# Roundings of two units in eight moved from GpSimd to VectorE in a cross-attention kernel

## The chip, the cores and the metric

The kernel runs on all 8 cores of one Trainium2 chip. Each core does one of the 8 batch entries, with the same program and the same weights; the cores exchange nothing. The metric is the device time of the slowest core, in microseconds (us).

## The reference

For each batch entry the reference computes, in float32:

```
h   = layernorm(x)                                  # x: 128 x 512
a   = rmsnorm(h) * ln_weight
q,k,v = a @ Wq.T, ctx @ Wk.T, ctx @ Wv.T            # 32 heads of 128: 128 x 4096 each
s   = q k^T + position_bias, masked, softmax        # per head 128 x 128
x   = x + h + (s v) @ Wout.T
z   = layernorm(x)
out = x + best-of-8 routed rank-16 update of z      # router weights, A, Bw
```

Nearly all bytes are the four weight matrices, 4096 x 512 float32 each, 8 MB each. Every core reads them all.

## The kernel before

**Split products.** TensorE multiplies float32 data in a rounded form (fp32r). To keep float32's accuracy the kernel splits each operand into a `high` part, the rounded value, and a `low` part, what rounding lost, and adds three products: high x high, high x low and low x high. Every block of weights therefore needs two passes before TensorE can use it: a **rounding**, raw to `high`, which one engine does as a copy into an fp32r tile, and a **subtraction**, `low` = raw - high (line 451 on VectorE, 281 on GpSimd).

**Units.** Weights come in units, `(w, g, b, n)`: the matrix `w` (k, q, v or o), the group `g` of 4 heads (0 to 7), the first block `b` of four and the number `n` of blocks in the unit. A block is 128 partitions x 512 floats. The first twelve units (k, q, v of group 0) and four of the last (o of group 6) hold one block (256 KB); the other 56 hold two (512 KB, 128 x 1024). There are 72 units, numbered `m` in the order in which TensorE uses them. From group 1 on a group has eight: k, k, q, q, v, v, o, o, where the two o units belong to the group before.

**Order of work.** `step_order()` (line 50) writes one list of steps, `STEPS`. All engines walk through the same list, each doing its own part of a step, and meet through semaphores. A middle group is k1, `norm` of the group before, k2, q1, q2, `turn_p` of the group before, `turn_k`, v1, `heads` of the group before, `turn_q`, v2, o1, `scores`, o2.

- SyncE issues all loads in one queue. The raw weights have 14 slots; unit m is loaded into slot m % 14 once the low part of unit m - 14 is done. `load_bias` (line 241) loads a group's bias behind that group's first v unit.
- ScalarE rounds most units (line 331), moves every PSUM result that is not a low part, and does the exponentials (line 359). It rounds `HIGHS_AHEAD` units ahead of TensorE: 3, 4, then 5 from unit 32 on.
- VectorE makes the low parts (line 451) `LOWS_AHEAD` units ahead: 2, 3 from unit 8, 4 from unit 28. In `shift_scores` (462) it adds masked bias and scores and takes the row maximum; in `norm_probs` (468, 470, 472) it divides the exponentials by their sums; `low_heads` (477) makes the low part of the heads' output.
- GpSimd rounds 18 units (line 290): in each group the second v unit and the second o unit, by `POOL_HIGHS`, and units 5, 9 and 13. Fifteen of them are 128 x 1024 and three 128 x 512. It walks the list with `highs_at`, so up to 5 units ahead. It also adds bias and mask, `masked_bias(g)` (line 275) at the group's first v step, makes the low parts of units 2 and 6, and sums the router's weights (318 to 321).
- TensorE does the products of a unit in `project` (612 to 614) or `output` (624, 625, 628), which wait for the unit's low part. Line 628 needs `heads_low`; `turn_p` (695) needs the divided probabilities; `last_output` (643 to 647) needs the last two units whole.

In what follows the **period** of a middle group is the time from one `heads_low` to the next.

The parts of the code that hand out the roundings, on GpSimd before the change:

```
for m in highs_at(UNIT_NO[step]):
    if m in POOL_HIGH_NO:
        round_unit(m)        # waits: unit loaded, slot of high free
...
if step[0] == "v" and step[1] and step[2] == 0:
    masked_bias(step[1])     # waits: bias loaded, probs buffer free
```

Of the kernel before, what the change touches and what calls it, by code (L numbers as in the profile page):

```python
# [29 lines left out]
RAW_SLOTS = 14  # L30
SPLIT_SLOTS = 8
# [42 lines left out]
UNITS = [s for s in STEPS if s[0] in ("k", "q", "v", "o")]  # L74
# [6 lines left out]

POOL_HIGHS = {("v", 2), ("o", 2)}
FIRST_POOL_HIGHS, FIRST_POOL_LOWS = {5, 9, 13}, {2, 6}

# [8 lines left out]


def numbered(units):
    return {m: n for n, m in enumerate(units)}


EVERY = range(len(UNITS))
POOL_HIGH_NO = numbered(m for m in EVERY if pool_rounds(m))  # L100
ACT_HIGH_NO = numbered(m for m in EVERY if m not in POOL_HIGH_NO)
POOL_LOW_NO = numbered(sorted(FIRST_POOL_LOWS))
# [14 lines left out]
def lows_at(n):  # L117
    return ahead(n, LOWS_AHEAD)


def build(nc, x, ctx_t, weights, mask, bias, ln_weight, router, lora_b, out):
    with ExitStack() as ctx:
# [6 lines left out]
        def sem(name):  # L129
            return ctx.enter_context(nc.semaphore(name))  # L130

        raw = sb("raw", [P, RAW_SLOTS, UNIT])
# [39 lines left out]
        ctx_high_ready, ctx_low_ready = sem("ctx_high_ready"), sem("ctx_low_ready")  # L172
        act_high, pool_high, unit_used = sem("act_high"), sem("pool_high"), sem("unit_used")
        dve_low, pool_low = sem("dve_low"), sem("pool_low")
# [20 lines left out]
        def columns(m):  # L195

            return slice(0, UNITS[m][3] * COLS)
# [12 lines left out]
        def wait_high(engine, m):  # L210
            if m in POOL_HIGH_NO:
                engine.wait_ge(pool_high, POOL_HIGH_NO[m] + 1)
            else:
                engine.wait_ge(act_high, ACT_HIGH_NO[m] + 1)

# [109 lines left out]
        def _(act):  # L325
# [107 lines left out]
            nc.scalar.activation(x_mid[:], z[:], ACT.Identity, bias=small[:, 12:13]).then_inc(x_mid_ready, 1)  # L433
            act.wait_ge(weighted_turned, 1)
            nc.scalar.copy(weighted_t[:], score_banks[0][:, 0:S]).then_inc(weighted_moved, 1)

        @block.vector
        def _(dve):
            steps = [0]

            def then(ins):

                steps[0] += 1
                ins.then_inc(dve_step, 1)
                dve.wait_ge(dve_step, steps[0])

            def low_unit(m):
# [86 lines left out]
            for step in STEPS:  # L534
                if step in UNIT_NO:
                    for m in lows_at(UNIT_NO[step]):
                        if m in DVE_LOW_NO and m >= FIRST_UNITS:
                            low_unit(m)
# [262 lines left out]
```

## Time and profile before

| | |
|---|---|
| median of 3 runs | 146.17 us (145.03, 147.46, 146.17) |
| profiled execution, its own time | 145.44 us |
| its span, slowest core (core 7) | 143.7 us; the eight cores 141.6 to 143.7 us |
| TensorE busy (products) | 129.6 us, 90% of the span |
| VectorE busy | 121.3 us, 84% |
| ScalarE busy | 97.3 us, 68% |
| GpSimd busy | 47.0 us, 33% |
| bytes by DMA | 37.13 MB, 258 GB/s over the span |

The span is the time from the first to the last instruction of one core. The execution's own time is 1.7 us longer than the span; that part lies outside the program's instructions. Busy shares are of the whole span, and products on TensorE overlap their neighbours: each lasts about 0.39 us, and the next starts 0.23 us after it. Where TensorE waits, the distance between two starts tells more than the busy share.

### The profile page before, as it was taken

What the parts mean: (1) busy time and instruction counts of PE and PEld (TensorE: products, weight loads), DVE (VectorE), ACT (ScalarE), POOL (GpSimd) and SP (SyncE); (2) the same over time, 40 slices, a digit from 0 to 9 for tenths busy, and PEclk for the clock granted to TensorE, in tenths of its full rate; (3) what the DMA queues carried; (4) which work ended last, traced back from release to release, by engine and by line L of the source; (5) the groups of instructions that cost most, each with busy time, mean ns of one, the idle gap of its engine ahead of it and who ended that gap; (6) DMA issues with size and microseconds to landing.
All of it is one profiled execution on the core that took longest, in us unless ns stands there. A gap on an engine that the chain in (4) does not pass through costs nothing.

```text
span 143.7 us, 2146 instructions; the slowest of 8 cores (141.6 to 143.7 us)
## 1 busy us (share of the span) xinstructions
PE 129.6 (90%) x673; PEld 105.9 (74%) x673; DVE 121.3 (84%) x229; ACT 97.3 (68%) x192; POOL 47.0 (33%) x46
## 2 busy tenths in 40 slices
PE   5647999899899999979998999999999699999892
PEld 5425778568588978858886888788888488987870
DVE  0169696999998999799979999999799999697672
ACT  4144699697758795869586878687898168494340
POOL 3005508049014901360224025401704958400000
PEclk9999999999999999999999999999999999999999
DMA  4799999999999999999999999999999950000002
GB/s 89 156 305 328 321 327 323 360 327 343 331 302 341 311 320 336 331 306 350 346 339 331 319 330 325 294 306 340 328 355 295 321 216 8 0 0 5 0 0 73
DMA packets 12683, 37.13 MB, mean 258 GB/s; under 512 B 1664, under 2 KB 1920, under 8 KB 12672
## 3 DMA queue, kind: packets, MB, share of 16 engines
q1 hardware_dynamic: 12672, 37.00, 80.2%
q8 instruction: 5, 0.08, 0.2%
q14 instruction: 6, 0.05, 0.1%
HBM read 36.73 MB, written 0.26 MB: 258 GB/s over the span
## 4 chain that ended last, share of the span: by engine, by line
DVE 53%; PE 22%; ACT 9%; issue 7%; DMA 5%; POOL 1%; SPq 1%; DVEq 0%; POOLq 0%
DVE low L451 38%; ACT probs L359 5%; DMA x_in<-in_x 5%; DVE probs L472 5%; ACT high L331 3%; PE project_bank L612 3%; PE project_bank L614 3%; PE project_bank L613 3%; DVE heads_low L477 3%; DVE factor L468 2%; PE out_bank L628 1%; POOL high L290 1%; PE score_bank L685 1%; PE heads_bank L708 1%; DVE small L489 1%
## 5 line engine op out<-in xcount | busy, mean ns | idle before, releaser
L451 DVE TENSOR_TENSOR low<-raw,high 128x1024 fp32r<-128x1024 f32 (+1 forms) x70 | 85.9, 1266 | 9.1 <-ACT high L331 8.1
L331 ACT CAST high<-raw 128x1024 fp32r<-128x1024 f32 (+1 forms) x54 | 49.9, 949 | 5.5 <-DMA raw<-in_weights 5.5
L290 POOL TENSOR_SCALAR high<-raw 128x1024 fp32r<-128x1024 f32 (+1 forms) x18 | 26.3, 1462 | 65.8 <-DMA raw<-in_weights 62.7
L612 PE MATMUL project_bank<-high,ct_high 128*128 128x512 f32 x64 | 28.1, 439 | 4.2 <-DVE low L451 4.2
L614 PE MATMUL project_bank<-high,ct_low 128*128 128x512 f32 x64 | 26.0, 407 | 0.0
L613 PE MATMUL project_bank<-low,ct_high 128*128 128x512 f32 x64 | 26.0, 406 | 0.0
L359 ACT ACTIVATE probs<-probs,neg_max 128x128 f32<-128x128 f32 x32 | 12.5, 391 | 13.3 <-DVE neg_max L462 13.3
L612 PEld LDWEIGHTS project_bank<-high,ct_high 128*128 128x128 f32 x64 | 12.5, 196 | 7.9 <-DVE low L451 6.0
L614 PEld LDWEIGHTS project_bank<-high,ct_low 128*128 128x128 f32 x64 | 12.6, 197 | 3.0
L613 PEld LDWEIGHTS project_bank<-low,ct_high 128*128 128x128 f32 x64 | 12.7, 198 | 1.9
L275 POOL TENSOR_TENSOR probs<-bias_in,mask_add 128x512 f32<-128x512 f32 x8 | 13.6, 1698 | 0.0
L612 PE MATMUL project_bank<-high,xt_high 128*128 128x512 f32 x32 | 12.7, 398 | 0.1
L614 PE MATMUL project_bank<-high,xt_low 128*128 128x512 f32 x32 | 12.5, 390 | 0.0
L613 PE MATMUL project_bank<-low,xt_high 128*128 128x512 f32 x32 | 12.5, 390 | 0.0
L624 PE MATMUL out_bank<-high,heads_high 128*128 128x512 f32 x28 | 11.8, 420 | 0.0
L628 PE MATMUL out_bank<-high,heads_low 128*128 128x512 f32 x28 | 9.4, 407 | 2.1 <-DVE heads_low L477 1.9
L625 PE MATMUL out_bank<-low,heads_high 128*128 128x512 f32 x28 | 11.0, 392 | 0.0
L708 PEld LDWEIGHTS heads_bank<-probs_t,values 128*128 128x128 f32 x64 | 8.3, 191 | 0.6
L685 PEld LDWEIGHTS score_bank<-k_t,q_t 128*128 128x128 f32 x64 | 8.3, 191 | 0.6
L685 PE MATMUL score_bank<-k_t,q_t 128*128 128x128 f32 x64 | 8.5, 275 | 0.0
L708 PE MATMUL heads_bank<-probs_t,values 128*128 128x128 f32 x64 | 8.4, 274 | 0.0
L628 PEld LDWEIGHTS out_bank<-high,heads_low 128*128 128x128 f32 x28 | 4.9, 188 | 4.7 <-DVE heads_low L477 3.8
(113 smaller groups left out, 182.4 us busy)
## 6 DMA issues: line engine op xcount, KB each, us to landing
raw<-in_weights SPq DMA_DIRECT2D x56, 512.0 KB, 18.0
raw<-in_weights SPq DMA_DIRECT2D x16, 256.0 KB, 7.4
bias_in<-in_bias SPq DMA_DIRECT2D x8, 256.0 KB, 17.3
router_sb<-in_router SPq DMA_DIRECT2D x1, 272.0 KB, 16.7
ct_in<-in_ctx_t SPq DMA_DIRECT2D x1, 256.0 KB, 3.6
x_in<-in_x SPq DMA_DIRECT2D x1, 256.0 KB, 6.8
lora_sb<-in_lora_b SPq DMA_DIRECT2D x1, 256.0 KB, 18.3
out<-y SPq DMA_DIRECT2D x2, 128.0 KB, 1.8
```

The costliest lines, as they stand in the source:

```text
L275: nc.gpsimd.tensor_tensor(probs[:, g % 2], bias_in[:, g % 2], mask_add[:].unsqueeze(1).to_broadcast([P, GH, S]), ALU.add).then_inc(bias_ma ...
L290: nc.gpsimd.tensor_scalar(high[:, m % SPLIT_SLOTS, columns(m)], raw[:, m % RAW_SLOTS, columns(m)], 1.0, 0.0, ALU.mult, ALU.add).then_inc(p ...
L331: nc.scalar.copy(high[:, m % SPLIT_SLOTS, columns(m)], raw[:, m % RAW_SLOTS, columns(m)]).then_inc(act_high, 1)
L359: nc.scalar.activation(probs[:, g % 2, j, :], probs[:, g % 2, j, :], ACT.Exp, bias=neg_max[:, j:j + 1], scale=-1.0, accum_out=sums[:, j:j ...
L451: nc.vector.tensor_tensor(low[:, n, cols], raw[:, m % RAW_SLOTS, cols], high[:, n, cols].bitcast(F32), ALU.subtract).then_inc(dve_low, 1)
L612: nc.tensor.matmul(project_bank(w, g)[:], rows_high[:, c, :], w_high, start=(c == 0), stop=False)
L613: nc.tensor.matmul(project_bank(w, g)[:], rows_high[:, c, :], w_low, start=False, stop=False)
L614: last = nc.tensor.matmul(project_bank(w, g)[:], rows_low[:, c, :], w_high, start=False, stop=(c == C - 1))
L624: nc.tensor.matmul(out_bank[:], heads_high[:, g % 2, head(j)], w_high, start=(g == 0 and j == 0), stop=False)
L628: last = nc.tensor.matmul(out_bank[:], heads_low[:, g % 2, head(j)], w_high, start=False, stop=(g == NG - 2 and j == GH - 1))
L685: last = nc.tensor.matmul(score_place(j), q_t[:, head(j)], k_t[:, head(j)], start=True, stop=True)
L708: last = nc.tensor.matmul(heads_bank[:, head(j)], values[:, g % 2, head(j)], probs_t[:, head(j)], start=True, stop=True)
```

## The change

GpSimd rounds no units any more. The same 18 units are rounded by VectorE, with `tensor_copy` in place of GpSimd's multiply by 1 and add 0. The copy of unit m stands directly ahead of the subtraction of unit m, so it is done at the place of `lows_at`, not `highs_at`: 2, 3 or 4 units ahead of TensorE where GpSimd went 3, 4 or 5 ahead. The copy signals a semaphore of its own, `dve_high`, and the subtraction waits for it. ScalarE's units stay ScalarE's. GpSimd keeps the sums of bias and mask, the low parts of units 2 and 6 and the router's sums.

```diff
-POOL_HIGHS = {("v", 2), ("o", 2)}
-FIRST_POOL_HIGHS, FIRST_POOL_LOWS = {5, 9, 13}, {2, 6}
+POOL_HIGHS = set()
+FIRST_POOL_HIGHS, FIRST_POOL_LOWS = set(), {2, 6}
+DVE_HIGHS, FIRST_DVE_HIGHS = {("v", 2), ("o", 2)}, {5, 9, 13}
...
+def dve_rounds(m):
+    w, g, b, n = UNITS[m]
+    return m in FIRST_DVE_HIGHS or (w, b) in DVE_HIGHS and (g > 0 or w == "o")
...
+DVE_HIGH_NO = numbered(m for m in EVERY if dve_rounds(m))
+ACT_HIGH_NO = numbered(m for m in EVERY if m not in POOL_HIGH_NO and m not in DVE_HIGH_NO)
...
+            elif m in DVE_HIGH_NO:
+                engine.wait_ge(dve_high, DVE_HIGH_NO[m] + 1)
...
+            def round_unit(m):
+                dve.wait_ge(slot_loaded[m % RAW_SLOTS], 16 * (m // RAW_SLOTS + 1))
+                if m >= SPLIT_SLOTS:
+
+                    dve.wait_ge(unit_used, m - SPLIT_SLOTS + 1)
+                nc.vector.tensor_copy(high[:, m % SPLIT_SLOTS, columns(m)], raw[:, m % RAW_SLOTS, columns(m)]).then_inc(dve_high, 1)
...
                     for m in lows_at(UNIT_NO[step]):
+                        if m in DVE_HIGH_NO:
+                            round_unit(m)
                         if m in DVE_LOW_NO and m >= FIRST_UNITS:
                             low_unit(m)
```

## Rows read from the trace of the kernel before

**Rows 1.** The page: busy time of each engine, its share, its instructions.
```profile
PE 129.6 (90%) x673; PEld 105.9 (74%) x673; DVE 121.3 (84%) x229; ACT 97.3 (68%) x192; POOL 47.0 (33%) x46
```

**Rows 2.** Busy time by stretch: stretch, length, busy per engine, PEclk, DMA share, GB/s.
```profile
90.00:104.00 14.00, 14.00 (x77) 11.79 (x76) 13.05 (x22) 11.05 (x22) 4.47 (x3) 1.00 0.99 317
113.00:130.00 17.00, 16.61 (x93) 14.22 (x94) 15.71 (x38) 11.19 (x30) 8.72 (x7) 1.00 0.24 86
```

**Rows 3.** Timeline of TensorE: start, duration, line, tiles [idle before <-releaser].
```profile
62.29 0.66 PE L695 MATMUL probs_bank<-ident,probs 128*128 128x128 f32 x4 [0.76 <-DVE probs L472]
...
77.61 0.66 PE L695 MATMUL probs_bank<-ident,probs 128*128 128x128 f32 x4 [0.63 <-DVE probs L472]
...
113.39 0.72 PE L628 MATMUL out_bank<-high,heads_low 128*128 128x512 f32 x2 [1.37 <-DVE heads_low L477]
```

**Rows 4.** Groups by line and shape: count, busy us, mean ns, idle before.
```profile
L451 DVE TENSOR_TENSOR low<-raw,high 128x1024 fp32r<-128x1024 f32 x56 | 76.5, 1404 | 5.2 <-ACT high L331 4.2 <-POOL high L290 0.9
L290 POOL TENSOR_SCALAR high<-raw 128x1024 fp32r<-128x1024 f32 x15 | 23.7, 1579 | 63.8 <-DMA raw<-in_weights 62.1 <-PE out_bank L628 1.6
L524 DVE TENSOR_SCALAR base_rows<-x_in,small 128x512 f32<-128x512 f32 x1 | 0.5, 546 | 0.0
```

**Rows 5.** Timeline of VectorE and GpSimd: the division with and without a rounding beside it.
```profile
44.83 0.16 DVE L468 TENSOR_SCALAR factor<-sums 128x4 f32<-128x4 f32 x1
...
45.24 0.69 DVE L472 TENSOR_TENSOR probs<-probs,factor 128x512 f32<-128x512 f32 x1
...
74.41 1.34 POOL L290 TENSOR_SCALAR high<-raw 128x1024 fp32r<-128x1024 f32 x1 [2.60 <-DMA raw<-in_weights]
74.76 1.02 DVE L468 TENSOR_SCALAR factor<-sums 128x4 f32<-128x4 f32 x1
75.72 1.29 POOL L275 TENSOR_TENSOR probs<-bias_in,mask_add 128x512 f32<-128x512 f32 x1
76.02 1.53 DVE L472 TENSOR_TENSOR probs<-probs,factor 128x512 f32<-128x512 f32 x1
```

**Rows 6.** The chain that ended last, in order of time: start, us, what.
```profile
31.48 6.46 DVE low L451 x4
...
60.85 1.39 DVE probs L472
62.24 5.62 DVE low L451 x4
...
77.55 4.54 DVE low L451 x4
82.10 0.60 DVE heads_low L477
...
96.34 0.60 DVE heads_low L477
...
102.09 2.38 DVE low L451
...
109.53 3.20 DVE low L451 x2
```

**Rows 7.** Timeline of VectorE and of the load queue: a short tensor-scalar; a bias issue.
```profile
20.00 0.22 DVE L528 TENSOR_SCALAR mask_add<-mask_in 128x128 f32<-128x128 uint8 x1
...
66.07 0.88 SPq L245 DMA_DIRECT2D bias_in<-in_bias  x1
```

**Rows 8.** DMA issues on the page: size and median time to landing.
```profile
bias_in<-in_bias SPq DMA_DIRECT2D x8, 256.0 KB, 17.3
```

**Rows 9.** Timeline of VectorE and TensorE at the end.
```profile
127.68 0.69 DVE L472 TENSOR_TENSOR probs<-probs,factor 128x512 f32<-128x512 f32 x1
128.29 2.96 DVE L451 TENSOR_TENSOR low<-raw,high 128x512 fp32r<-128x512 f32 x3
128.77 0.60 PE L695 MATMUL probs_bank<-ident,probs 128*128 128x128 f32 x4
132.33 0.39 PE L643 MATMUL project_bank<-high,heads_high 128*128 128x256 f32 x1
```

More of the change, by code:

```diff
@@ L100 @@
 POOL_HIGH_NO = numbered(m for m in EVERY if pool_rounds(m))
-ACT_HIGH_NO = numbered(m for m in EVERY if m not in POOL_HIGH_NO)
+DVE_HIGH_NO = numbered(m for m in EVERY if dve_rounds(m))
+ACT_HIGH_NO = numbered(m for m in EVERY if m not in POOL_HIGH_NO and m not in DVE_HIGH_NO)
 POOL_LOW_NO = numbered(sorted(FIRST_POOL_LOWS))
@@ L172, in build @@
         ctx_high_ready, ctx_low_ready = sem("ctx_high_ready"), sem("ctx_low_ready")
-        act_high, pool_high, unit_used = sem("act_high"), sem("pool_high"), sem("unit_used")
+        act_high, pool_high, dve_high, unit_used = sem("act_high"), sem("pool_high"), sem("dve_high"), sem("unit_used")
         dve_low, pool_low = sem("dve_low"), sem("pool_low")
```

## The prediction

> **What bounds the kernel now.** I read the busy times first [rows 1]: TensorE 90%, VectorE 84%, GpSimd 33%. These are averages, so the stretches come next. From 90 to 104 us TensorE is busy for 14.00 of 14.00 us and the DMA engines for 0.99 of the time, with VectorE at 13.05 [rows 2]. Three resources run at nearly the same pace. After 113 us the DMA share falls to 0.24 while TensorE still has 16.61 of 17 us of work [rows 2]: TensorE is behind the loads at the end, so it sets the end, and a wait of TensorE in the middle is paid in full. The loads are no wait of its own there.
>
> Then I looked for those waits. TensorE stands still for 0.76 us at 61.5 and 0.63 us at 77, both times for the divided probabilities, and for 1.37 us at 112 for `heads_low` [rows 3]. All three are VectorE being late. Between them a period without a wait takes 96.34 - 82.10 = 14.24 us [rows 6], and that is TensorE's own pace.
>
> Why VectorE is late stands in its durations. A subtraction of 128 x 1024 takes 1404 ns in the mean [rows 4], but four in a row take 4.54 us where nothing disturbs them, 1.135 each, and 6.46 or 5.62 us elsewhere [rows 6]. The division's first step takes 0.16 us alone and 1.02 us when a rounding of GpSimd started 0.35 us before it; its last step takes 0.69 alone and 1.53 beside the sum of bias and mask, which ends at 77.01, 0.54 before the step does [rows 5]. So an instruction of VectorE that meets one of GpSimd waits for that one to end and then works at full speed. The mean excess of a subtraction is 1404 less about 1214 (1.135 and an overlap of 0.08), 0.19 us times 56, or 10.6 us.
>
> **What is added: 18 copies on VectorE.** The trace has no large one-input copy from SBUF to SBUF on VectorE. Below: tensor-scalar with constants takes 0.16 us for 4 columns [rows 5] and 0.22 for 128 [rows 7], 0.48 ns a column, so 0.65 us for 1024. Above: it could be no faster than the two-input subtraction, 1.21 us. Between them lies `base_rows`, 546 ns for 512 columns, with two scalars read per partition [rows 4]; less its share at 0.48 ns a column it has 0.30 us fixed, which would give 0.79. I take 0.68, near the low end, because a copy reads no scalars. The subtraction behind it waits for its semaphore; the division's second step starts 0.04 us after the first ended where two free subtractions overlap by 0.08, but the copy itself keeps that overlap at its front. So a copy adds 0.72 us to VectorE's chain, 1.44 a period; the three small ones about 0.45 each. In all 15 x 0.72 + 3 x 0.45 = 12.2 us, ends 11.6 and 20.5.
>
> The Trainium skill, page "VectorE: DVE Perf Modes", section "The perf-mode tier table", puts an fp32 copy in SBUF at two elements a cycle, 1227 ns for 2048 columns and an fp32 `tensor_tensor` at 2293. An estimate from it for 1024 columns is 0.69 us, at which the sum below stands; no row here shows it at this size.
>
> **What is removed: 18 roundings on GpSimd**, 1579 ns each in the mean for the large ones [rows 4]. Nothing waits long for them; what they cost is VectorE's time beside them. Two fall in a period. The first mostly runs in VectorE's pause behind the scores and costs nothing; the second hits the division or a subtraction behind it, 0.85 us (1.02 less 0.16, or 3.20 for a pair less 2.35 [rows 5, 6]). And it pushes the sum of bias and mask behind itself: the rounding at 74.41 is followed by the sum at 75.72 [rows 5]. **What moves is that sum.** Its bias is issued at 66.07 [rows 7] and lands 17.3 us after issue [rows 8], at about 83. The division of that period ends where the four subtractions ahead of the `heads_low` at 96.34 begin, at 91.8, and starts about 3 us earlier. So the bias has landed some 6 us ahead of it. Without roundings ahead of it the sum starts on landing, meets the subtractions around `scores`, and holds one of them for up to 1.1 us. Behind the scores VectorE pauses for ScalarE's next rounding: 4.2 us of idle time ahead of the large subtractions ends so [rows 4], about 0.85 in each of five periods, and that hides part of it. The router's three small sums move earlier likewise; I take 0.4 us for them, between nothing and the 0.85 of one held subtraction. On SyncE's queue nothing is added or moved but the slots' release, tied to the subtractions, which shift by about 1 us against 17 us of queue. The copy's own waits cost nothing: the rounding at 74.41 starts on the unit's landing [rows 5] and the subtraction of that unit is the third of the four at 77.55 [rows 6], 5 us later; the slot of `high` is freed by the unit 8 before, which TensorE has long used when VectorE is 4 ahead. ScalarE's work stays.
>
> **The sum, along TensorE's waits.**
> - First periods: the four subtractions at 31.48 take 6.46 [rows 6]; free they take 4.54, with two copies 5.98, so `heads_low`, for which TensorE waits there, comes 0.5 earlier. What the sum of group 1 takes in its new place and what the first divide gains cancel: -0.5.
> - 61.5 us: the division's last step takes 1.39 [rows 6] and becomes 0.69; TensorE's 0.76 goes nearly whole. But four subtractions of 5.62 become 5.98, and TensorE next waits for `heads_low`: 0.7 - 0.4 = -0.3.
> - 77 us: the division loses 0.86 + 0.84 = 1.7 us of hindrance, of which 0.5 to 1.1 returns as the sum ahead of `scores`. TensorE's 0.63 goes. The four subtractions, free already, grow from 4.54 to 5.98: 1.44 more against 0.6 to 1.2 gained before them, and TensorE did not wait for `heads_low` there, so that some cover carries the rest: -0.6.
> - The period to 96 us: the same exchange, no wait before and none after: 0.
> - 112 us: the subtraction at 102.09 takes 2.38 and becomes 1.22; the pair at 109.53 takes 3.20 and becomes 2.35 [rows 6]; one copy lies between (0.72). `heads_low` comes 1.3 earlier; the router's sums give back 0.4. Of TensorE's 1.37, -0.9.
> - The end: one small copy comes ahead of the last division, 0.45; the division ends at 128.37 and TensorE turns its result at 128.77, so 0.05 is left uncovered. A small and a large copy lie before the last subtraction, which ended at 131.25 against a use at 132.33 [rows 9]: 1.08 of cover for 1.17. +0.2.
>
> Together -2.1 us on an execution of 145.44 us, 143.3. The median before is 0.73 us higher, so the same gain gives 144.1 for the median.
>
> **The rivals.**
> - *The copies run at the subtraction's pace*, 1.21 us, +0.53 each. From 90 to 104 us VectorE's 13.05 us of work [rows 2] hold 0.84 of hindrance in the division and 1.17 in the subtraction at 102.09; free it is 11.0. With two copies of 1.25, the pause of 0.85 and half a held subtraction, 0.5, it is 14.9 in 14.0. VectorE sets the pace from 38 us on: five periods of +0.9 are +4.5, less about 1.1 of the terms above, +3.4: 149.6 us. It decides from a copy of about 0.8 us on, where that sum reaches 14.0. For it: no row has this copy. Against it: `base_rows`, 546 ns, is faster than the 0.69 of two inputs at the same size.
> - *VectorE cannot carry 1.44 more behind the division.* The sum of bias and mask lands so that it holds both a subtraction and a copy, and `heads_low` is late in most periods; gain and loss cancel: 146.2. For it: the sum above is 13.8 in 14.0 us with copies of 0.68, or 0.2 us of air, and 14.4 where a sum of GpSimd costs its full 1.1.
> - *All three waits go whole*, and 1.1 us of the first periods: 0.76 + 0.63 + 1.37 + 1.1 = 3.9, 142.3. It happens if the sums fall into the pause behind the scores. For it: the third wait is longest and the roundings are ahead of it twice.
> - *The lock goes against VectorE.* The trace shows mutual waiting when the two engines meet. The copies would meet the sums too, if the sums landed behind the division: 1.1 a period on six periods, +4 after cover, 150. Page "SBUF — State Buffer", section "Who interferes with whom", of the Trainium skill says that a two-port copy and a GpSimd instruction block each other for the whole instruction; it agrees with [rows 5]. Against it: the bias lands 6 us ahead of the division.
>
> **The numbers.** The forecast has 0.50, and about a quarter of it, 0.13, lies beyond 2% (2.9 us, about what a measurement here can tell from no change). No net gain 0.20, all waits gone 0.16, copies at full time 0.09, lock against VectorE 0.05. Faster by over 2%: 0.13 + 0.16 = 0.29. Within: 0.37 + 0.20 = 0.57. Slower: 0.09 + 0.05 = 0.14. The range for 8 in 10 goes from 141.9, the gain of all waits with 0.4 of noise, to 148.4, part of the way to the slow rival.
>
> **What would show it.** The copy at 0.65 to 0.8 us; subtractions at 1214 ns but for some eight that met a sum; the divide's first step at 0.16 in every period; TensorE's idle at 61.5 and 77 gone and that at 112 under 0.6; VectorE about as busy as before, 84 to 88%; GpSimd near 20 us. I am wrong if copies take over 0.8, if `heads_low` ends TensorE's waits in most periods, or if the sums hold VectorE ahead of `scores` so that the exponentials come later.

## The result and the profile after

| | before | after |
|---|---|---|
| profiled execution, its own time | 145.44 us | 144.05 us |
| its span, slowest core | 143.7 us (core 7) | 142.2 us (core 0); the eight 140.8 to 142.2 |
| median of all executions, first measurement | 149.69 us (145.03 to 154.34, 12) | 144.44 us (143.92 to 149.06, 12) |
| the same, on another chip | 148.44 us (147.59 to 156.48, 23) | 144.34 us (143.64 to 145.16, 6) |

The ratio after to before is 0.9898, 95% interval 0.9863 to 0.9934, in the first measurement, and 0.9725, 0.9691 to 0.9759, in the second. All medians here are of all executions, while the ratios leave out those in which one die ran long at a lower clock and those over 1.5% above the same kernel's fastest.

The kernel after takes nearly the same time on both chips; the kernel before varies more, and the experiments say in part by what. Nine of the first twelve times of the kernel after are 143.9 to 144.8 us. In each of the other three (146.89, 148.44 and 149.06 us) one core ended late, at 145.1, 146.7 and 147.3 us. So late single cores are rarer after the change, but not gone. Why the kernel before took 151.9 to 154.3 us in six of its first twelve executions, no run here shows.

The page of after, busy times [rows 1]:

```profile
PE 128.5 (90%) x673; PEld 105.4 (74%) x673; DVE 123.2 (87%) x247; ACT 97.2 (68%) x192; POOL 19.2 (14%) x28
```

After, VectorE's groups by shape [rows 4] (count, busy us, mean ns, idle time before and what ended it):

```profile
L468 DVE TENSOR_TENSOR low<-raw,high 128x1024 fp32r<-128x1024 f32 x56 | 71.3, 1298 | 4.9 <-ACT high L340 4.4
...
L462 DVE CAST high<-raw 128x1024 fp32r<-128x1024 f32 x15 | 10.3, 686 | 0.0
...
L489 DVE TENSOR_TENSOR probs<-probs,factor 128x512 f32<-128x512 f32 x8 | 5.5, 692 | 0.3
...
L485 DVE TENSOR_SCALAR factor<-sums 128x4 f32<-128x4 f32 x8 | 1.3, 160 | 0.0
```

The copies take 0.686 us. On this core, the slowest, the division's steps take 0.16 and 0.69 us in all eight periods, where the slow ones took 1.02 and 1.53 [rows 5]. (On cores 2 and 3 the first division still takes 1.2 us, and on cores 2, 4 and 6 the sixth takes 0.44.) The subtractions fell from 1404 ns to 1298, not to the free 1214: what is left is (1.298 - 1.214) x 56 = 4.7 us, the length of a few sums of GpSimd. VectorE gained 18 instructions and only 1.9 us of busy time.

The timeline of VectorE and GpSimd after, from `heads_low` near 95 us to the one near 111 us:

```profile
95.03 0.68 DVE L494 TENSOR_TENSOR heads_low<-heads_bank,heads_high 128x512 fp32r<-128x512 f32 x1
95.63 3.45 DVE L468 TENSOR_TENSOR low<-raw,high 128x1024 fp32r<-128x1024 f32 x2
99.01 0.28 DVE L479 CUSTOM_DVE_ANT_0 probs<-score_bank,probs 128x128 f32<-128x128 f32 x1
...
101.95 1.23 DVE L468 TENSOR_TENSOR low<-raw,high 128x1024 fp32r<-128x1024 f32 x1 [0.88 <-ACT high L340]
103.10 0.16 DVE L485 TENSOR_SCALAR factor<-sums 128x4 f32<-128x4 f32 x1
...
108.97 2.36 DVE L468 TENSOR_TENSOR low<-raw,high 128x1024 fp32r<-128x1024 f32 x2
111.25 0.69 DVE L494 TENSOR_TENSOR heads_low<-heads_bank,heads_high 128x512 fp32r<-128x512 f32 x1
```
```profile
96.16 1.83 POOL L284 TENSOR_TENSOR probs<-bias_in,mask_add 128x512 f32<-128x512 f32 x1 [13.25 <-DMA bias_in<-in_bias]
97.96 1.46 POOL L327 TENSOR_TENSOR router_part<-router_sb 128x136 f32<-128x136 f32 x1
```

The same stretch of VectorE before:

```profile
96.26 0.68 DVE L477 TENSOR_TENSOR heads_low<-heads_bank,heads_high 128x512 fp32r<-128x512 f32 x1
96.86 2.34 DVE L451 TENSOR_TENSOR low<-raw,high 128x1024 fp32r<-128x1024 f32 x2
99.14 0.28 DVE L462 CUSTOM_DVE_ANT_0 probs<-score_bank,probs 128x128 f32<-128x128 f32 x1
```

The sum starts when its bias lands, at 96.16 us, and the pair of subtractions beside it takes 3.45 us where a free pair takes 2.36: 1.1 us ahead of `scores`. And TensorE after, its two later waits for `heads_low` with the last product before each [rows 3] (a third, of 0.49 us, ends at 66.71):

```profile
94.91 0.40 PE L644 MATMUL out_bank<-low,heads_high 128*128 128x512 f32 x1
95.77 0.73 PE L647 MATMUL out_bank<-high,heads_low 128*128 128x512 f32 x2 [0.46 <-DVE heads_low L494]
...
109.97 0.39 PE L644 MATMUL out_bank<-low,heads_high 128*128 128x512 f32 x1
111.99 0.74 PE L647 MATMUL out_bank<-high,heads_low 128*128 128x512 f32 x2 [1.62 <-DVE heads_low L494]
```

The waits for the divided probabilities, 0.76 and 0.63 us, are 0.23 us and none. But TensorE waits 0.46 us near 95, where it did not, and 1.62 near 110 us, where it waited 1.37.

To compare progress on all cores I took the start of TensorE's first product on a unit, from its first on unit 13 (at about 25.5 us), mean of the eight cores of a profile. The last four columns are experiments below. (Some expectations say "block 63" for unit 63, and "blocks" for units.)

| unit (about) | before | after | only v | only o | only 63 | 63 back |
|---|---|---|---|---|---|---|
| 28 (55 us) | 29.84 | 28.86 | 30.55 | 30.26 | 29.80 | 29.14 |
| 40 (77 us) | 52.29 | 50.38 | 53.79 | 51.79 | 52.26 | 50.72 |
| 56 (105 us) | 80.56 | 79.27 | 82.76 | 79.93 | 80.57 | 79.11 |
| 59 (113 us) | 88.41 | 87.60 | 92.29 | 87.79 | 87.75 | 89.22 |
| end | 116.91 | 116.25 | 121.35 | 116.53 | 116.61 | 118.70 |

In these profiles the change gained 1.9 us by 77 us and had given 1.1 of them back by 113 us. Second profiles of the two kernels, on other chips, have 52.77 and 50.94 at unit 40, 89.29 and 87.36 at unit 59, and end at 117.99 and 116.01. So a figure of this table moves by half a microsecond from profile to profile, and for the kernel before by one.

### The profile page after: what moved, and what is told of

Its sections match the earlier page's. It is cut to its first block, busy times and chain, and to the rows that moved or that the text cites. A ratio compares the mean times of both kernels' runs of the same rounds, so it can differ in the third digit from the quotient of the medians.

```text
span 142.2 us, 2146 instructions; the slowest of 8 cores (140.8 to 142.2 us)
## 1 busy us (share of the span) xinstructions
PE 128.5 (90%) x673; PEld 105.4 (74%) x673; DVE 123.2 (87%) x247; ACT 97.2 (68%) x192; POOL 19.2 (14%) x28
## 4 chain that ended last, share of the span: by engine, by line
DVE 35%; PE 22%; DMA 17%; issue 12%; ACT 10%; SPq 1%; DVEq 0%; ACTq 0%
DVE low L468 23%; DMA raw<-in_weights 17%; ACT high L340 4%; ACT probs L368 4%; DVE high L462 4%; PE project_bank L631 3%; PE project_bank L633 3%; PE project_bank L632 3%; DVE heads_low L494 2%; PE out_bank L647 1%; PE score_bank L704 1%; PE heads_bank L727 1%; PE turn_bank L680 1%; DVE small L506 1%; PE out_bank L643 1%
## 5 line engine op out<-in xcount | busy, mean ns | idle before, releaser
L468 DVE TENSOR_TENSOR low<-raw,high 128x1024 fp32r<-128x1024 f32 (+1 forms) x70 | 82.4, 1206 | 7.6 <-ACT high L340 6.8
L284 POOL TENSOR_TENSOR probs<-bias_in,mask_add 128x512 f32<-128x512 f32 x8 | 12.0, 1495 | 80.7 <-DMA bias_in<-in_bias 77.3
L631 PEld LDWEIGHTS project_bank<-high,ct_high 128*128 128x128 f32 x64 | 12.4, 194 | 6.4 <-DVE low L468 4.6
L633 PEld LDWEIGHTS project_bank<-high,ct_low 128*128 128x128 f32 x64 | 12.4, 194 | 2.9
L462 DVE CAST high<-raw 128x1024 fp32r<-128x1024 f32 (+1 forms) x18 | 11.5, 641 | 0.0
L631 PEld LDWEIGHTS project_bank<-high,xt_high 128*128 128x128 f32 x32 | 6.1, 192 | 3.8 <-DVE low L468 2.6
```

The source lines that it names most:

```text
L284: nc.gpsimd.tensor_tensor(probs[:, g % 2], bias_in[:, g % 2], mask_add[:].unsqueeze(1).to_broadcast([P, GH, S]), ALU.add).then_inc(bias_ma ...
L462: nc.vector.tensor_copy(high[:, m % SPLIT_SLOTS, columns(m)], raw[:, m % RAW_SLOTS, columns(m)]).then_inc(dve_high, 1)
L468: nc.vector.tensor_tensor(low[:, n, cols], raw[:, m % RAW_SLOTS, cols], high[:, n, cols].bitcast(F32), ALU.subtract).then_inc(dve_low, 1)
L631: nc.tensor.matmul(project_bank(w, g)[:], rows_high[:, c, :], w_high, start=(c == 0), stop=False)
L633: last = nc.tensor.matmul(project_bank(w, g)[:], rows_low[:, c, :], w_high, start=False, stop=(c == C - 1))
```

## Experiments

Each ratio is to the kernel before on the same chip, and there were four chips; as the kernel before differs by chip, ratios of different chips do not compare. On the first ran the four up to the copies at the subtraction's pace, on the second the next four, on the third the kernel before again, the router's sums early, only v and both edits of order, on the fourth only o and the two with unit 63.

**The sum in another place.** In `masked_bias`:

```
                     pool.wait_ge(probs_turned, g - 1)
+                if g:
+                    pool.wait_ge(scores_shifted, g * GH)
```

> The kernel after the change, in which GpSimd's sum of bias and mask for group g also waits until VectorE has shifted the scores of group g - 1, so that it runs in VectorE's pause. Theory P (the place of the sum holds VectorE back ahead of the scores, 1.1 us in the periods that end near 95 and 111 us): the subtraction ahead of the scores is never held, TensorE's waits for heads_low near 95 and 110 us (0.6 and 1.8 us) shrink by 1.2 us or more together, and the kernel is 1.0 to 1.5 us faster than after the change, ratio to the kernel before 0.980 to 0.983. Theory C (the copies' 1.44 us a period alone make heads_low late): the waits shrink by under 0.4 us and the ratio stays at 0.988 to 0.991.

144.91 us, 0.9797 [0.9737, 0.9857]. The sum now runs in VectorE's pause, and the pair behind `heads_low` is free (core 0):

```profile
95.63 2.35 DVE L470 TENSOR_TENSOR low<-raw,high 128x1024 fp32r<-128x1024 f32 x2
```

The eight cores of the first profile of after show it without an edit, since the bias does not land at the same time on each. On cores 0, 1, 3, 5 and 7 the sum starts at 96.2 to 96.6 us, ahead of the maxima; there TensorE's wait at 110 us is 2.0 us from start to start (1.62 idle), and the spans are 141.8 to 142.2. On cores 2, 4 and 6 it starts at 97.6 or later; the wait is 0.9 to 1.2, and the spans are 140.8 and 140.9. So an early sum goes with some 1.2 us in that profile. With the edit it is late on every core, and the distance is 1.9 us on one and at most 1.44 on the others. But the kernel is no faster: median and mean end (116.03 against 116.25, and 116.01 when after was profiled again) are no better than after's. And in that second profile of after no sum is early, yet the spans go from 140.8 to 142.7 us.

Another wait takes over part of the gain. Ahead of the heads' products near 107 us, which need the turned probabilities (`probs_t`), and ahead of `heads_low` near 111 us, TensorE's distances between starts, mean of the eight cores, are 0.38 and 1.66 us in the first profile of after, 0.86 and 0.87 in the second, 0.85 and 1.00 with this edit, and 0.98 and 0.24 in the next run, without copies; 0.23 is no wait. Part of what leaves the second place appears at the first.

**No copies.** The copies of all units from 20 on cover 2 columns; the rest of those high parts keeps older values:

```
+cols = columns(m) if m < 20 else slice(0, 2)
-nc.vector.tensor_copy(high[:, m % SPLIT_SLOTS, columns(m)], raw[:, m % RAW_SLOTS, columns(m)])
+nc.vector.tensor_copy(high[:, m % SPLIT_SLOTS, cols], raw[:, m % RAW_SLOTS, cols])
```

> The kernel after the change with VectorE's rounding of units 20 and above cut to 2 of 1024 columns, so that 12 of the copies cost about 0.17 us in place of 0.69; the rest of the high part of those units keeps what stood there. Price of the copies on the path. Theory C: heads_low is in time in every period and the kernel gains 2.0 us or more against after the change, ratio 0.975 or less. Theory P: TensorE gains only where it waits for heads_low, 0.6 at 66, 0.6 at 95 and 0.5 to 1.0 of the 1.8 us at 110, and the sums still hold the scores back, so 1.2 to 1.8 us, ratio 0.977 to 0.982.

**Small sums.** The sums of bias and mask of groups 2 to 7 cover 2 columns of one head, in place of 512 in all; the other scores go without new bias and mask.

> The kernel after the change with GpSimd's sum of bias and mask for groups 2 to 7 cut to 2 of 512 columns; the rest of the scores go without new bias. Price of the sums that are left on GpSimd. Theory P: 1.2 to 1.8 us faster than after the change, ratio 0.977 to 0.982, about as much as with the sum behind the scores or a little more. Theory C: under 0.5 us, ratio 0.986 to 0.991.

143.19 us, 0.9702 [0.965, 0.9755], and 144.03 us, 0.9745 [0.968, 0.9809]. The thirteen cut copies still take 0.25 us each, so VectorE is freed of some 5.4 us. The kernel ends only 0.7 us sooner by the profiles (115.55 against 116.25; 1.2 by the medians), and with small sums 0.8 (115.48; 0.4 by the medians, all on different chips). The waits for `heads_low` near 95 and 110 us go, and others appear. Without copies, ScalarE and TensorE near 76 us (core 0):

```profile
75.34 1.05 ACT L340 CAST high<-raw 128x1024 fp32r<-128x1024 f32 x1 [1.77 <-DMA raw<-in_weights]
...
76.77 0.59 ACT L376 COPY probs_t<-probs_bank 128x512 f32<-128x512 f32 x1
```
```profile
77.46 0.79 PE L728 MATMUL heads_bank<-probs_t,values 128*128 128x128 f32 x5 [0.97 <-issue]
```

ScalarE stands at its next rounding until that unit's load lands; the copies that empty TensorE's banks queue behind it, and TensorE starts on `probs_t` when its copy has ended, at 77.36 (the profile names no releaser there). The list of waits adds up ScalarE's, on core 0 without copies, on core 0 of after, on core 7 of before:

```profile
ACT high L340 <- DMA raw<-in_weights: 18.5, 19, 2.5
```
```profile
ACT high L340 <- DMA raw<-in_weights: 8.7, 10, 2.3
```
```profile
ACT high L331 <- DMA raw<-in_weights: 5.5, 5, 2.3
```

On the eight cores it is 15.5 to 22.9 us without copies, 5.2 to 14.7 after and 5.2 to 8.3 before. So the loads are the next limit, through ScalarE's order, within about a microsecond.

**Copies at the subtraction's pace.** The copy becomes `tensor_tensor(high, block, block, ALU.max)`.

> The kernel after the change with each of VectorE's 18 roundings done as a two-input maximum of the block with itself, which I expect at 1.21 us for 1024 columns where the copy takes 0.69. It tests the rival of slow copies, 3.4 us slower than the kernel before, ratio 1.02 to 1.03. If VectorE had slack behind the division, the ratio would stay under 1.0: by theory P there is slack in the periods up to 80 us, which gives 1.00 to 1.02; by theory C each of some ten copies on the path costs 0.53 us, 5 us, ratio 1.02 to 1.03.

155.66 us, 1.0551 [1.0488, 1.0615]: +11.2 us on the kernel after for 15 x 0.53 = 8 us more of work. The copies' group, and one of TensorE's waits on core 1:

```profile
L463 DVE TENSOR_TENSOR high<-raw 128x1024 fp32r<-128x1024 f32 x15 | 18.3, 1218 | 0.0
```
```profile
87.79 0.73 PE L648 MATMUL out_bank<-high,heads_low 128*128 128x512 f32 x2 [2.61 <-DVE heads_low L495]
```

The granted clock on its page, that of core 3:

```profile
PEclk9985799999999999999988888888888888888888
```

It is 0.81 from 75 us to the end, on cores 2 to 7. But core 1, at full clock from 25 us to its last 2 us, ends at 152.4 us against their 153.3 to 153.7; the slowest core of the kernel after, in its first profile, ends at 142.2. So about 10 us are VectorE's lateness and some 1 us the clock's. On core 1 TensorE's distances ahead of `heads_low` near 71, 88, 104 and 121 us are 1.94, 3.01, 2.63 and 2.80 us, where products without a wait lie 0.23 apart.

**The kernel before with small sums.** The same cut, roundings on GpSimd.

> The kernel before the change with GpSimd's sum of bias and mask for groups 2 to 7 cut to 2 of 512 columns; the rest of the scores go without new bias. Price of the sums where they stood, behind two roundings. In the kernel after, the same cut gained about 0.8 us by the profiles. Theory P (the sums were moved to a place where they cost more): here they cost less than 0.8 us, ratio 0.995 or above. Theory S (a sum costs VectorE the same 1.1 us wherever it meets it, and in the kernel before it sat on the division): 1.5 to 2.5 us, ratio 0.983 to 0.990.

149.18 us, 1.0045 [1.0019, 1.007]: less work, and not faster. By unit 56 it was 2.2 us ahead of the kernel before (78.39 against 80.56). So theory P has the ratio right but not the reason: up to there the sums cost what theory S says. Then GpSimd on core 3, and TensorE:

```profile
110.71 1.93 POOL L292 TENSOR_SCALAR high<-raw 128x1024 fp32r<-128x1024 f32 x1 [7.91 <-DMA raw<-in_weights]
...
114.54 1.49 POOL L323 TENSOR_TENSOR router_part<-router_part 128x136 f32<-128x136 f32 x1
```
```profile
116.09 0.82 PE L679 MATMUL heads_bank<-router_part,ones 128*128 128x136 f32 x2 [3.76 <-POOL router_part L323]
```

The rounding of unit 63 waits until 110.71 for its load, and the router's three sums stand behind it. An earlier TensorE only waits longer for them: its distance between starts is 3.5 to 4.0 us on seven cores, and on each of these the granted clock is 0.5 for 3.4 us around its end. They end at 145.1 to 146.3 us. On core 4 the distance is 2.39, the clock stays up, and the core ends at 142.7.

**Router's sums in the residual's place**, in the kernel with the later sum: `pool.wait_ge(dve_step, 8)` ahead of them.

> The kernel after the change with the sum of bias and mask behind the scores of the group before, as in the run with that name, and GpSimd's three router sums held until VectorE has begun the short operations of its residual. Theory R (the router's sums, moved ahead of the last full division, make heads_low late near 110 us): the subtraction, the division and the copy near 102 to 106 us run undisturbed, heads_low comes 0.5 us earlier, and the kernel gains 0.3 to 0.6 us on the one with only the sum moved. Theory L (ScalarE's rounding that waits for its load holds the turned probabilities back near 106 us as soon as VectorE is earlier): the wait near 106 us grows by what the one near 110 us loses, gain under 0.2 us.

143.88 us, 0.9712 [0.9682, 0.9741], against 0.9725 [0.9691, 0.9759] for the kernel after on the same chip. The two can't be told apart. The distances ahead of `probs_t` and `heads_low` are 0.92 and 0.66 us against 0.86 and 0.87, which is nearer theory L than R.

**Roundings four units ahead**, not five, on top of that: `HIGHS_AHEAD = ((0, 3), (6, 4))`.

> As the kernel before this one, with ScalarE rounding 4 units ahead of TensorE from unit 32 on in place of 5, so that a rounding asks for its load one unit later. Theory L: ScalarE's waits for loads fall from some 11 us to under 5, TensorE's waits near 76 and 106 us for the turned probabilities go, 0.5 to 1.5 us faster than with 5 ahead. The other way: VectorE subtracts 4 ahead as well and waits for the rounding of the same step, 0.5 us or more a period, and the kernel is 2 to 4 us slower.

148.95 us, 1.0003 [0.9967, 1.004]. It takes back all the gain: VectorE's subtraction, also four ahead, now waits for ScalarE's rounding of the same step (12.4 us in all against 6.2 in the run before, slowest cores). `heads_low` ends a wait of 0.49 us (0.87 from start to start) near 68, 83 and 98 us, and near 114 us the distance is 2.2 us on all eight cores; the clock did not fall there. ScalarE's order is not eased in this way.

**After, again**, on the second chip.

> The kernel after the change once more, beside the next three on one chip, as their base. Ratio to the kernel before 0.986 to 0.994, as measured first.

144.34 us, 0.9725 [0.9691, 0.9759], outside the expected range. The kernel after is as it was in the first measurement; the one before is slower.

**Before, again, and with the router's sums early.** The second edit, in GpSimd's program, puts them ahead of the rounding of unit 63:

```
-if step == ("scores", ROUTER_GROUP):
+if step == ("v", ROUTER_GROUP, 0, 2):
```

> The kernel before, once more, for a second profile of it on this chip. Theory R (in the kernel before, the router's sums stand behind GpSimd's rounding of block 63, which waits for its load, so TensorE waits for them in some executions and runs at the lower clock afterwards): in an execution above 147 us, TensorE has a gap of 2 to 4 us ahead of the product with router_part at 111 to 116 us, GpSimd's router sums end just before the end of that gap, and the granted clock drops to 0.5 of full speed within the next 5 us; time 147 to 148.5. Rival Q (the whole period is slower on this chip, for instance by later loads): the 2 us are spread over all periods, and the router's sums end before TensorE wants them. Ratio 1.00 either way.

> The kernel before with one edit: GpSimd makes the router's three sums right behind the sum of bias and mask of group 6, ahead of the rounding of block 63, and not behind it; all roundings stay where they were. Theory R: the 2 to 3 us that the kernel before loses in its longer executions go, 144.8 to 145.8 us, ratio 0.975 to 0.99: most of what the change was measured to gain here came from clearing GpSimd's queue ahead of the router's sums. Rival Q (the gain comes from the earlier roundings in every period): 147 to 148, ratio 0.995 to 1.00.

148.48 us, 1.0021 [0.9965, 1.0077], and 147.73 us, 1.0035 [0.999, 1.008]. In the profile of the first, seven cores end at 143.5 to 144.3 us and core 1 at 147.0. TensorE on core 1, GpSimd's wait in front, and the granted clock of its page:

```profile
113.07 0.73 PE L628 MATMUL out_bank<-high,heads_low 128*128 128x512 f32 x2 [0.41 <-DVE heads_low L477]
113.64 1.05 PE L685 MATMUL score_bank<-k_t,q_t 128*128 128x128 f32 x8
116.73 0.61 PE L677 MATMUL heads_bank<-router_part,ones 128*128 128x136 f32 x2 [2.04 <-POOL router_part L321]
...
117.99 0.63 PE L614 MATMUL project_bank<-high,ct_low 128*128 128x512 f32 x1
```
```profile
PEclk9999999999999999999999999999999969999999
```

Behind the wait the products take 0.63 us where they take 0.39: the clock is at its lower level, 1.2 of 2.4 GHz, for 3.4 us. The seven other cores have no such fall there. The first expectation holds for this execution. The cure of the second does not. With the router's sums early (core 1) the rounding of unit 63 meets the pair of subtractions in front of `heads_low` instead:

```profile
110.06 1.73 POOL L290 TENSOR_SCALAR high<-raw 128x1024 fp32r<-128x1024 f32 x1 [4.41 <-DMA raw<-in_weights]
```
```profile
109.65 3.21 DVE L449 TENSOR_TENSOR low<-raw,high 128x1024 fp32r<-128x1024 f32 x2
```
```profile
113.51 0.73 PE L626 MATMUL out_bank<-high,heads_low 128*128 128x512 f32 x2 [1.35 <-DVE heads_low L475]
```

TensorE's distance between starts is 1.7 to 2.3 us there on the eight cores. On the two with the longest (2.20 and 2.34) the clock fell to 0.5 for 3.4 us; they end at 145.5 and 145.7 us, the others at 143.2 to 144.6. The queue was one of two ways in which the same rounding makes the wait.

**Half of the change: only v, then only o, on VectorE.** `DVE_HIGHS` without `("o", 2)`, which stays in `POOL_HIGHS` (with the router's sums early); then the other way round (with them in their old place, behind no rounding of o).

> Half of the change: VectorE rounds the first three blocks and those of v, GpSimd keeps those of o; the router's sums stand ahead of the rounding of block 63, as in the run before this one. Theory C (each copy on VectorE costs heads_low its length where heads_low ends TensorE's wait, the waits near 66, 95 and 110 us): one copy of 0.69 us less in each period, heads_low earlier by up to 0.7 us, 143.6 to 144.3 us, a little faster than the whole change. Rival G (GpSimd's rounding of 1.05 us, stretched by VectorE's two-input work, makes the block of o late): a wait for the low part of o's second block appears, 144.6 to 145.6 us, between the two kernels.

> The other half of the change: VectorE rounds the first three blocks and those of o, GpSimd those of v, with the router's sums in their old place. In the half with v on VectorE the rounding of o on GpSimd still met the division (its first step 1.02 us, its last 1.54) and VectorE also carried the copy: 1.0114 of the kernel before. If either rounding alone meets the division as both loads land together, the same here: TensorE's waits of 0.6 us for probs near 61 and 77 us stay, 147.5 to 149.5 us, ratio 1.00 to 1.012: the two halves each lose and only the whole gains. If it was o's alone that met it: the waits near 61 and 77 go, 144 to 145.5, ratio 0.97 to 0.985, and rounding 63 on VectorE also keeps the clock up.

Only v: 149.64 us, 1.0114 [1.0081, 1.0147], slower than before. Only o: 144.37 us, 0.991 [0.9867, 0.9952]. Alone, the v half loses and the o half takes nearly the time of the whole change. With only v moved (core 3), GpSimd's rounding of o still meets the division and VectorE carries a copy as well:

```profile
74.88 1.77 POOL L299 TENSOR_SCALAR high<-raw 128x1024 fp32r<-128x1024 f32 x1 [11.33 <-DMA raw<-in_weights]
```
```profile
75.66 1.02 DVE L483 TENSOR_SCALAR factor<-sums 128x4 f32<-128x4 f32 x1
...
76.93 1.54 DVE L487 TENSOR_TENSOR probs<-probs,factor 128x512 f32<-128x512 f32 x1
78.39 0.68 DVE L460 CAST high<-raw 128x1024 fp32r<-128x1024 f32 x1
```

Near 76 us the division's first step takes 1.02 to 1.26 us on all eight cores. By unit 56 the kernel is 2.2 us behind the one before, and near 115 us `heads_low` makes distances of 2.50 to 2.81 us on all cores, with the clock at 0.5 for 3.4 us on five; it ends 4.4 us behind (121.35 against 116.91). With only o moved, core 1:

```profile
42.57 2.12 POOL L299 TENSOR_SCALAR high<-raw 128x1024 fp32r<-128x1024 f32 x1 [10.99 <-DMA raw<-in_weights]
```
```profile
43.69 1.02 DVE L485 TENSOR_SCALAR factor<-sums 128x4 f32<-128x4 f32 x1
...
44.96 1.53 DVE L489 TENSOR_TENSOR probs<-probs,factor 128x512 f32<-128x512 f32 x1
...
60.95 0.16 DVE L485 TENSOR_SCALAR factor<-sums 128x4 f32<-128x4 f32 x1
...
61.35 0.69 DVE L489 TENSOR_TENSOR probs<-probs,factor 128x512 f32<-128x512 f32 x1
```

On all eight cores the division is hit near 44 us, by the rounding of v, and free (0.16 us) near 61, 76 and 91. So from 61 us on it was o's rounding that did the harm, and v's before that: at unit 28 this kernel is behind the one before (30.26 against 29.84), at unit 40 it is ahead by 0.5 us where the whole change is by 1.9. Both expectations for the v half were wrong: it was neither a little faster than the whole nor between the two kernels, since I had counted the copy and not the meeting that stayed.

**Both edits of order on the kernel before**, sum behind the scores and router's sums early.

> The kernel before with the router's sums early and with the sum of bias and mask of a group held back until the scores of the group before have been shifted (the place that gave 0.3 to 0.6 us in the kernel after). The roundings stay on GpSimd. If the roundings as such are worth what the first periods show (2 us by 77 us), this stays at 145 to 146 us, ratio 0.98 to 0.99, against 143.9 for the same two edits with the roundings on VectorE. If the gain of the change was only one of order on GpSimd's queue, it comes to 144 us or less. If the later sum holds GpSimd's next rounding back (1.05 us behind 1.28), it is slower, 146 to 148.

147.57 us, 0.9972 [0.9924, 1.0019]. Order on GpSimd's queue alone gives nothing. The time is in the 146 to 148 us expected if the later sum holds GpSimd's next rounding back; that this is the reason was not looked at.

**Unit 63 alone, both ways.** One rounding of 18 moved in the kernel before; and moved back in the kernel after.

```
-    return m in FIRST_DVE_HIGHS or (w, b) in DVE_HIGHS and (g > 0 or w == "o")
+    return m == 63                      # dve_rounds; GpSimd keeps all others
```

> The kernel before with one of the 18 roundings moved: block 63 (o, group 5, second half), whose rounding falls at 110 to 112 us, is done by VectorE. Theory K (in the kernel before, this one rounding makes TensorE wait at 112 us, by heads_low or by the router's sums, over 2 us on one core in six, and such a core runs 3.4 us at half the clock and ends 2.4 us later; the slowest of eight sets the time): no core with the clock at 0.5 near 115 us and none over 145.3, 145.9 to 146.5 us, ratio 0.985 to 0.992, while the period before 96 us stays as in the kernel before. Theory M (the wait at 112 us comes from VectorE being late by then in every period, wherever block 63 is rounded): clock falls stay in most executions, 147 to 148, ratio 0.995 to 1.00.

> The kernel after with the rounding of block 63 back on GpSimd, ahead of the router's sums as in the kernel before; all other roundings stay on VectorE. Theory K: TensorE's wait near 110 us grows to 2 us and more (router's sums or heads_low), on some cores the clock falls to 0.5 for 3.4 us, 145.5 to 147 us, ratio 0.985 to 0.995. Theory M (what counts is how early VectorE is by then): the 2 us gained by 77 us absorb it, VectorE has one copy of 0.69 us less ahead of heads_low, 143.6 to 144.4, ratio 0.97 to 0.975.

Only 63: 145.41 us, 0.9995 [0.9962, 1.0029], outside the 0.985 to 0.992 of theory K. Moved back: 148.38 us, 1.0065 [1.002, 1.0111]; by the medians it is 1.7% slower. On this chip the kernel before took 145.91 us, and only 4 of its 232 core spans were over 145.3 us, so there was little for the first to cure: it had none of 88. Its stretch from unit 56 to 59 is 7.18 us against 7.85. The second decides: its early periods keep the whole gain (79.11 at unit 56), and that one rounding then costs more than all of it. TensorE and GpSimd on core 3:

```profile
110.52 0.73 PE L647 MATMUL out_bank<-high,heads_low 128*128 128x512 f32 x2 [0.74 <-DVE heads_low L494]
111.09 1.05 PE L704 MATMUL score_bank<-k_t,q_t 128*128 128x128 f32 x8
114.18 0.50 PE L696 MATMUL heads_bank<-router_part,ones 128*128 128x136 f32 x2 [2.04 <-POOL router_part L330]
```
```profile
108.96 1.81 POOL L299 TENSOR_SCALAR high<-raw 128x1024 fp32r<-128x1024 f32 x1 [10.19 <-DMA raw<-in_weights]
...
113.66 0.47 POOL L330 TENSOR_TENSOR router_part<-router_part 128x136 f32<-128x136 f32 x1
```

The clock fell to 0.5 for 3.4 us on four of its eight cores; these end at 143.8 to 144.8 us, the other four at 142.7 to 143.5.

## Why the prediction was right and where it failed

- *The copy*: forecast 0.68 us, 0.686 measured. The estimate of 0.69 from the Trainium skill, page "VectorE: DVE Perf Modes", section "The perf-mode tier table", agrees. The rival of 1.21 us was priced too low: 149.6 forecast, 155.66 measured, of which some 1 us was the clock's.
- *The division*: right, 0.16 and 0.69 in every period of the slowest core, and TensorE's waits at 61.5 and 77 us fell to 0.23 and nothing. Of an instruction of VectorE and one of GpSimd that meet, the later one waits: with only v moved, the rounding that starts at 74.88 ends at 76.65, and the division's first step, 0.16 us alone, lasts from 75.66 to 76.68. The Trainium skill, page "SBUF — State Buffer", section "Who interferes with whom", has it that the later one is blocked until the other ends, and the trace agrees.
- *Up to 77 us*: forecast -1.4 in sum, measured -1.9 (52.29 to 50.38) and -1.8 by the second profiles. Mechanism right, size low: by unit 28, near 55 us, the first periods had given 1.0 where I had 0.5, and the rest 0.9 as forecast.
- *The period to 96 us*: forecast 0. The sum did hold the pair ahead of `scores` by the 1.1 us that I had allowed. But I had no wait behind it, and there is one of 0.46. Units 48 to 50 take 6.84 us where they took 6.37.
- *112 us, the term that failed.* I forecast `heads_low` 1.3 us earlier by what VectorE saves in this stretch, and -0.9 of TensorE's wait. The saving came: from the maxima of the scores to `heads_low` VectorE took 13.52 us before (99.14 to 112.66) and takes 12.24 after (99.01 to 111.25), 1.28 less. But VectorE entered the stretch only 0.13 us earlier, and TensorE came to the place 1.7 earlier, at 109.97 where it came at 111.63, by the very terms above this one. A wait is the distance between two times, and I had moved only one of them. The wait grew from 1.37 to 1.62. As TensorE stands until `heads_low`, all that lies ahead of it counts as the 1.4 us by which that came earlier (112.66 to 111.25), not as the 2.3 of my sum. With the end's loss of 0.15 that makes -1.3; the profiled executions differ by 1.39.
- *Why `heads_low` wasn't earlier still.* On the slowest core the pair ahead of `scores` lost at 96 us what had been gained: VectorE began the maxima of the scores at 99.01, before at 99.14, though its `heads_low` was 1.2 earlier (95.03 against 96.26). That is the course that I named last among the signs of being wrong, the sums holding VectorE ahead of `scores`. Whether it happens hangs on when the bias lands: on five of eight cores in one profile, on none in the other. Where it does not happen, part of the wait stands near 107 us instead.
- *Loads*: "no wait of its own" was true of the trace before and false about a microsecond further on, as the run without copies shows.
- *The rival "VectorE cannot carry 1.44 more"* saw the right place, `heads_low`, but not its size: the run without copies gained 0.7 us by the profiles, 1.2 by the medians, for 5.4 us less of work, after which the loads hold.
- *The router's sums*: forecast to give back 0.4 us. On the slowest core they end near 101 us and VectorE's next subtraction takes 1.23, free; they cost nothing. On cores 2, 4 and 6, and on all eight of the second profile, they end later and the division's first step takes 0.44 for 0.16. To have them ahead of unit 63 is worth more: behind it they stand in the waits of 2.04 and 3.76 us shown above.
- *The end*: forecast +0.2, measured +0.15 (28.50 to 28.65 us from unit 59 to the end).
- *The median before*: I took 0.73 us over the profiled execution as scatter. On three of four chips the kernel before takes 148.0 to 148.5 us; the slowest of eight cores sets the time, and single cores fall behind by some 2.5 us. Of its core spans 43 of 176, 74 of 376 and 14 of 88 were over 145.3 us there; of the kernel after, 2 of 96 in the first measurement and none of 48 in the second. One profile of the kernel before has such a core, and it had the lower clock behind a wait near 115 us. For spans without a profile this is an inference. Nor is it the whole of the gain of 4.1 us on the second chip: there the median core span itself fell from 144.35 to 141.55. The time of 144.44 us itself was near the forecast of 144.1, but a gain of 2.7% on one chip and of 1.0% on another was not the -2.1 us that I had worked out.

**Open**: why one chip has few such cores and the others many; what made the three late cores of the kernel after, of which there is no profile; and why the typical core of the kernel before ends at 142.7 us on one chip and 144.1 on another. A fall of the clock near 115 us is not all of it: in the second profile of the kernel before seven cores have none and end at 143.5 to 144.3 us. Of cores with a distance of 2.2 to 2.9 us some fell to the lower clock and some did not.

## What to carry to other kernels

Add waits up as times, not as savings: for each place where two engines meet, carry both arrival times forward, and what one of them gained ahead of it can't be had again. Look at what a queue holds behind an instruction that waits for a load (here the router's sums behind one rounding): it costs more, the faster everything else gets. Half of a change can be worse than none, where it brings the cost to one engine and leaves the meeting that the other half would end.

## What the runs showed of the hardware

- In seven profiles (the second of the kernel before, both runs with the router's sums early and the roundings on GpSimd, small sums before, only v, unit 63 moved back, copies at the subtraction's pace) the granted clock fell from 1 to 0.5, 2.4 to 1.2 GHz, for 3.4 us in mid-kernel, on one to seven of the eight cores. Each time it was within 2 us of the end of a distance of 2.2 to 4.0 us between two starts of TensorE; products then took 0.63 us for 0.39. Behind other such distances, up to 2.8 us, it did not fall. With unit 63 moved back the four cores with the fall end on average at 144.3 us, the four without at 143.1.
- A third value occurred once: 0.81 from 75 us to the end on six of eight cores, with the copies at the subtraction's pace.
- GpSimd's sum of 128 x 136 takes 0.47 us alone and up to 1.49 beside VectorE's two-input work; its rounding of 128 x 1024 takes 1.05 alone and up to 2.18 when met.
- A maximum of one tile with itself takes 1218 ns for 1024 columns, as the subtraction of two tiles does (1214), where the one-input copy takes 686.
